# Two attention layers in one stream: weighings in two groups of six, one output cast moved, eight constants loaded later

## The diff under test

In TensorE's stream layer 0's weighings are grouped as units 0 to 5 and 6 to 11 in place of three times four. The first group comes after score unit 7; the second keeps its place between layer 1's score units 1 and 2. The second half of value tile 4 and the turn of the row maxima move ahead of score unit 6, value tile 5's first half behind unit 9, and the first half of layer 1's key tile 0 ahead of layer 1's first score. ScalarE casts the first output half ahead of layer 1's exponentials, takes value tile 4 and the row maxima one exponential earlier, and layer 1's exponentials 0 and 1 wait for weighings 6 and 7 of layer 0. In the queue of SyncE four of the eight `bvp` loads and the four `low_rows` loads move behind the gathers.

```diff
-            for j in range(4):
-                for rows in (32 * j, 32 * j + 16):
-                    sp.dma_start(bvp[rows:rows + 16, :], bv[j]).then_inc(const_in, 16)
-            with nc.allow_non_contiguous_dma(reason="64 single numbers, once"):
+            def load_bv(first):
                 for j in range(4):
-                    sp.dma_start(low_rows[32 * j + 16:32 * j + 32, :], ones[0:16, 0:1]).then_inc(const_in, 16)
+                    sp.dma_start(bvp[32 * j + first:32 * j + first + 16, :], bv[j]).then_inc(const_in, 16)
+
+            load_bv(0)
...
             load_w1(1, wq1)
             load_x(1)
+            load_bv(16)
+            with nc.allow_non_contiguous_dma(reason="64 single numbers, once"):
+                for j in range(4):
+                    sp.dma_start(low_rows[32 * j + 16:32 * j + 32, :], ones[0:16, 0:1]).then_inc(const_in, 16)
             rows0(0)
...
                 def w0(u):
                     if n is not None:
-                        for i in range(u, u + 4):
+                        for i in range(u, u + 6):
                             weigh(0, i, n)
...
                 s0(5)
-                w0(0)
-                s0(6)
                 v1(4, 1)
                 if b is not None:
                     transpose_max1(b)
+                s0(6)
                 s0(7)
-                v1(5, 0)
+                w0(0)
+                s0(8)
+                s0(9)
                 if m is not None:
                     transpose_x(0, m)
-                s0(8)
-                s0(9)
-                w0(4)
+                v1(5, 0)
                 s0(10)
                 s0(11)
                 if b is None:
                     queries0(m)
                 v1(5, 1)
+                k1(0, (0,))
                 s1(0)
                 s1(1)
-                w0(8)
+                w0(6)
 
                 s1(2)
-                k1(0, (0,))
                 s1(3)
...
                 if u >= NPROB:
                     act.wait_ge(prob_used[layer], b * 12 + u - NPROB + 1)
+                elif layer == 1 and u < 2 and b < LAST:
+                    act.wait_ge(prob_used[0], b * 12 + 12 + NPROB + u + 1)
...
-                    if u == 6 and b is not None:
+                    if u == 5 and b is not None:
                         values1(4, b)
                         row_max1(b)
...
                 if b is not None:
                     values1(5, b)
+                if b is not None and n is not None:
+                    output0(0, n)
...
-                    if n is not None and u in (2, 3):
-                        if b is None and u == 3:
-                            key_tile0(0, m)
-                            key_tile0(1, m)
-                        output0(u - 2, n)
-                        if b is None and u == 3:
-                            w1_part(2)
+                    if b is None and u == 2:
+                        output0(0, n)
+                        key_tile0(0, m)
+                        key_tile0(1, m)
+                    if n is not None and u == 3:
+                        output0(1, n)
+                    if b is None and u == 3:
+                        w1_part(2)
```

## The program it belongs to

```python
def _L0_xattn_ref(x, context, Wq, bq, Wk, bk, Wv, bv, Wo, bo, ln_gamma, ln_beta):
    xn = layer_norm(x, ln_gamma, ln_beta)
    q = xn @ bit_quant(Wq).T + bq
    k = context @ bit_quant(Wk).T + bk
    v = context @ bit_quant(Wv).T + bv
    ...
    probs = jax.nn.softmax(jnp.einsum('bqhd,bkhd->bhqk', q, k) * SCALE, axis=-1)
    out = jnp.einsum('bhqk,bkhd->bqhd', probs, v).reshape(B, T, C)
    return residual + (out @ bit_quant(Wo).T + bo)

def _L1_xattn_ref(hidden_states, key_value_states, wq, wk, wv, wo, norm_w):
    normed = hidden_states * jax.lax.rsqrt(var + EPS) * norm_w
    q, k, v = split_heads(normed @ wq), split_heads(key_value_states @ wk), split_heads(key_value_states @ wv)
    attn = jax.nn.softmax(jnp.einsum('bhqd,bhkd->bhqk', q, k), axis=-1)
    ctx = jnp.einsum('bhqk,bhkd->bhqd', attn, v)
    return hidden_states + ctx.transpose(0, 2, 1, 3).reshape(b, q_len, 1024) @ wo
```

## Baseline

| | before |
|---|---|
| median of three runs | 1529.82 us |
| profiled execution | 1529.84 us |
| its span | 1528.0 us |
| granted TensorE clock, mean | 0.993 |
| busy PE, PEld | 97%, 69% |
| busy DVE, ACT, POOL | 71%, 73%, 60% |
| chain that ended last, PE's share | 95% |

### Profiler output for the unedited kernel

How to read it: one execution, slowest core, us unless ns; L and a number is a source line. 1 busy time by engine, 2 the same in 40 slices (tenths; PEclk the granted TensorE clock), 3 DMA queues, 4 the chain that set the end, 5 groups by cost and what they waited for, 6 DMA issues and landing times.

```text
span 1528.0 us, 50721 instructions
## 1 busy us (share of the span) xinstructions
PE 1487.3 (97%) x20548; PEld 1060.5 (69%) x20548; DVE 1078.0 (71%) x2787; ACT 1116.9 (73%) x2501; POOL 920.4 (60%) x1036
## 2 busy tenths in 40 slices
PE   4799999999999999999999999999999999999997
PEld 2477667777667777667777667777667777667765
DVE  7676777676777676777676777676777676777653
ACT  4577777777777777777777777777777777777773
POOL 4366656656656665656656656666656656656643
PEclk9899999999999999999999999999999999999999
DMA  6533343333343333343333343332343333343211
GB/s 150 139 69 67 61 80 75 66 72 66 61 80 74 67 72 68 60 80 74 67 72 66 62 80 73 68 72 64 64 80 73 68 72 67 60 81 72 56 33 33
DMA packets 167208, 109.34 MB, mean 72 GB/s; under 512 B 82058, under 2 KB 166146, under 8 KB 166978
## 3 DMA queue, kind: packets, MB, share of 16 engines
q1 hardware_dynamic: 166978, 106.12, 34.0%
HBM read 21.32 MB, written 3.67 MB: 16 GB/s over the span
## 4 chain that ended last, share of the span: by engine, by line
PE 95%; DVE 2%; ACT 1%; issue 1%; DMA 0%; POOL 0%; POOLq 0%; ACTq 0%
PE proj L545 16%; PE proj L531 16%; PE ops L643 12%; PE proj L678 6%; PE sps L617 6%; PE sps L612 6%; PE ops L636 5%; PE proj L557 5%; PE sps L618 5%; PE mps L479 3%; PE mps L573 3%; PE proj L496 2%; PE mps L586 2%; PE sps L586 1%; PE ops L496 1%; PE proj L664 1%
## 5 line engine op out<-in xcount | busy, mean ns | idle before, releaser
L1386 POOL TENSOR_TENSOR KA<-k,KA 64x375 f16<-64x375 f32 x512 | 470.4, 919 | 318.4 <-ACT k L889 290.9
L946 ACT ACTIVATE prob<-sps 128x448 f32<-128x448 f32 (+1 forms) x768 | 396.7, 548 | 71.2 <-PE sps L612 38.4
L888 ACT ACTIVATE KA<-proj 64x375 f16<-64x375 f32 x512 | 244.8, 478 | 150.3 <-PE proj L531 147.2
L1162 DVE TENSOR_REDUCE mx<-mps 112x1 f32<-112x375 f32 x512 | 255.9, 541 | 118.8 <-PE mps L586 65.7
L1162 DVE TENSOR_REDUCE mx<-sps 112x1 f32<-112x375 f32 x448 | 222.7, 539 | 19.8 <-PE sps L586 19.8
L643 PE MATMUL ops<-V,prob 128*64 128x65 f32 (+3 forms) x6144 | 199.8, 221 | 0.0
L643 PEld LDWEIGHTS ops<-V,prob 128*64 128x64 f32 (+3 forms) x6144 | 186.5, 130 | 14.0 <-issue 6.3
L617 PE MATMUL sps<-qA,KA 128*128 128x112 f16 x1536 | 192.8, 214 | 3.5 <-DMA qB<-mT 2.4
L618 PE MATMUL sps<-qB,KB 128*128 128x112 f16 x1536 | 191.8, 214 | 0.0
L617 PEld LDWEIGHTS sps<-qA,KA 128*128 128x128 f16 x1536 | 146.8, 98 | 38.8 <-issue 14.0
L531 PE MATMUL proj<-ctxh,wh 128*128 128x375 f16 x512 | 167.3, 327 | 0.5 <-ACT k L889 0.5
(11 more groups left out here) (139 smaller groups left out, 3209.8 us busy)
## 6 DMA issues: line engine op xcount, KB each, us to landing
KB<-KA SPq DMA_DIRECT2D x64, 384.0 KB, 5.6
qA<-qh SPq DMA_DIRECT2D x128, 112.0 KB, 2.5
K<-kh SPq DMA_DIRECT2D x64, 192.0 KB, 5.1
ctx<-in_ctxT SPq DMA_DIRECT2D x32, 375.0 KB, 5.8
q<-qh SPq DMA_DIRECT2D x64, 112.0 KB, 3.0
KR<-kh SPq DMA_DIRECT2D x128, 48.0 KB, 2.0
K<-kl SPq DMA_DIRECT2D x32, 192.0 KB, 5.0
x<-in_x SPq DMA_DIRECT2D x32, 112.0 KB, 2.2
```

The costliest lines, as they stand in the source:

```text
L888: nc.scalar.activation(KA[r, 2 * t + half, 0:S], bank[r, 0:S], ACT.Copy)
L946: nc.scalar.activation(prob[0:rows, u % NPROB, :], sps[0:rows, u % 2, 0:G], ACT.Exp, scale=SCALE1 if layer else SCALE0).then_inc(exp_done[ ...
L1162: nc.vector.tensor_reduce(mx[layer][0:T, at:at + 1], bank, AX.X, ALU.max).then_inc(max_done[layer], 1)
L1386: nc.gpsimd.tensor_tensor(out, a, hi, ALU.subtract).then_inc(done, 1)
```

## On the chip

New time over old: 1.0051, so slower.

The changed kernel takes 1537.37 us (median of five runs, 1536.25 to 1538.62) against 1529.82 us before, a ratio of 1.0051 with a 95% interval of 1.0038 to 1.0065. It is slower by about 7.6 us. The profiled execution has a span of 1536.8 us.

The account below looks back on a forecast made before the run. TensorE, never idle mid-run, was taken as the bound, over 31 batches of about 45.9 us; about +0.2 us a batch (+6 us) and -1 us at the start stood behind a forecast of 1534 us, between 1521 and 1541.

Parts of the forecast that it names:

- The saving of one change into quarter tiles: TensorE, layer 0's weighings: one of three changes into quarter tiles is shed, about 0.26 us a batch, 8 us in all.
- 0.75 us of streaming: Layer 0's weighings: the part of four units' 0.91 us explained by sixteen matmuls, four quarter tiles at once, at half pace.
- The wait for exponential 5 of layer 0: Layer 0's score unit 7 follows unit 6 without a weighing between and waits for exponential 5: 0.18 us lost.
- The wait at layer 1's score unit 7: TensorE arrives 5.60 us after the last weighings, the chain without slack takes 5.98: about 0.4 us of waiting.
- The sum: Per middle batch: -0.26 + 0.18 + 0.4, less some 0.1, so about +0.2 us, +6 us overall.
- rounding: Some 0.1 us subtracted from the batch's added terms to reach about +0.2 us.
- +6 and -1: +6 us from about +0.2 us in each batch, and -1 us from row scores beginning earlier.
- The cast moved forward: ScalarE's earlier output cast doesn't shorten the chain behind the last weighings, as ScalarE waits there for VectorE anyway.
- The start: Eight issues (about 4.4 us) leave the row gathers' way; row scores move from 23.68 to about 22.8: -1 us.

## Afterwards

### Why the prediction was right, and which terms were off

**Direction and size.** Forecast was 1534 us (1521 to 1541), slower by 4 us; measured were 1537.37 us, slower by 7.6 us. The main cause is a chain behind layer 0's last weighings: VectorE normalises the second half of the result, ScalarE casts it, and then ScalarE does exponential 4 of layer 1, the eviction of its key tile 0 and exponential 5, for which layer 1's score unit 7 waits. Unit 7 starts 6.08 us after the weighings' end both before and after the change, so whatever delays the weighings delays the batch. The change moved 0.48 us of key matmuls from behind the weighings to ahead of them and lost 0.19 us more in front, and with what it shed they end 0.31 us later in each batch. With exponential 4 put ahead of the cast, which takes one link out of the chain, and all else of the change kept, the kernel took 1530.45 us. With the key half put back and the rest kept it took 1533.06 us. With the key half moved alone in the kernel before it took 1540.34 us.

**The saving of one change into quarter tiles** was put at 0.26 us a batch. Six units take 1.30 us to the next score and four take 0.91, so a unit is 0.195 us and a group has a fixed 0.13 us, with 0.10 us ahead of it: 0.23 us. The Trainium skill, TensorEngine Tiling (Array Packing), section Key Properties, says that changing the tiling mode drains TensorE. By that rule, the trace agrees: 0.23 us go with each group and not with its units. The prediction's 0.75 us of streaming don't follow from the sixteen matmuls that it names; the trace has 32 for four units, and 32 at four at once and 0.093 us give 0.75. A further 0.1 us wasn't foreseen: before, 0.31 us passed from the last value matmul to layer 1's first score, where 0.22 is plain, with exponential 10 of layer 0 ending 0.17 us ahead of that score; with the key half between them that gap is closed.

**The wait for exponential 5 of layer 0** was put at 0.18 us and measured 0.19 us.

**The wait at layer 1's score unit 7** was put at about 0.4 us and measured 0.24 us, because 0.22 us of it fell earlier, ahead of unit 4, a wait that the prediction didn't have. It comes from the shared slots: with six units in the last group, exponential 0 of layer 1 must wait for the first of their weighings. ScalarE was free at about 734.9 us and began it at 735.08, 0.53 us behind the start of the weighings, and it begins 0.53 us behind them in all four kernels with groups of six; before, that exponential began at 731.13 us, 0.26 us ahead of the last weighings. The context's high part (0.72 us) stands behind exponential 1 and holds exponential 2, for which unit 4 waits. The two gaps make 0.46 us.

**The sum** was given as +0.2 us a batch after a "rounding" of 0.1 us that no row supported. Without it the forecast's own terms give +0.32 us. The measured terms are -0.23 - 0.1 + 0.19 + 0.22 + 0.24 = +0.32 us, which is what the batch grew by (45.86 to 46.18 us), 9.9 us over 31 batches. That the two sums agree to the hundredth is luck: 0.07 us more was shed than forecast and 0.07 us more was waited. The rounding is the step that failed, and it took some 3 us off the forecast. The time stated was also 1 us below the prediction's own +6 and -1. The same terms serve the two kernels that undo a part. With exponential 4 ahead of the cast the 0.24 us goes, and +0.08 us is left, where the batch grew by 0.07. With the key half put back both waits at units 4 and 7 go, and ahead of layer 1's first score 0.28 us is lost in place of 0.09: +0.15 us, where the batch grew by 0.13.

**The cast moved forward** was said not to shorten the chain, since ScalarE waits there for VectorE anyway. That held: ScalarE idled 1.17 us ahead of the second cast, where it had idled 0.59 before. The order that mattered was that of the second cast and exponential 4.

**The start** was put at -1 us. The row scores began 1.0 us earlier, as said, but with the moved loads alone the kernel took 1527.48 us, 2.4 us less. A term that the prediction didn't have is TensorE's pace. Its matmuls of 375 columns take 0.52 us until 29.2 us in the kernel before, and 0.32 us from 23.5 us on with the loads moved. There the granted clock is 0.50 (1.2 GHz) from 20.0 to 22.7 us and 1.00 (2.4 GHz) from 24.0 on; in the kernel before the record has 1.00 all along, against these durations, so its pace is read from the durations alone. In all five profiled kernels with the loads moved the 0.32 us hold from 25.0 us at the latest. With the loads in their old place and the key half moved alone, such a matmul took 0.32 us from 24.1 to 25.1 us, 0.52 again until 29.7 (granted clock 0.50 from 27 to 29 us) and 0.32 behind that. TensorE stood idle ahead of the row scores, for 0.81 and 0.95 us, in the two kernels with the loads in their old place, and in none of the others. That this idle time is what held the clock back isn't shown, nor how much of the 1.4 us beyond the earlier start the pace accounts for.

In the whole change 1.1 us of the gain at the start is given back: layer 0's first output projection begins at 51.53 us with the loads moved alone and at 52.62 us with the whole change. The pace isn't the reason: with exponential 4 ahead of the cast the 0.32 us come by 23.8 us, and the projection still begins at 52.60. What is left is the new order of the first turn, where layer 1 isn't at work yet; which part of it wasn't tested.

**What stays open** is whether the gap ahead of unit 4 costs anything in the changed kernel itself, where unit 7 waits for the chain anyway. Where the chain is a link shorter it is part of what the batch grew by, as the sum above shows. The kernel that was to close it alone, with the context's high part behind exponential 3, took 1572.43 us, because VectorE's multiplication in the normalisation then collided with GpSimd, and gives no answer.

### What to carry to other kernels

An engine that is 97% busy with no idle time shown can still run beside a chain with 0.1 us of slack. Before moving its work, find the loop that leaves it and comes back (here weighings, normalisation, cast, exponential, eviction, exponential, score) and count the loop's length against the work between its two ends; moving work from inside that stretch to ahead of it makes the batch longer by nearly that work (0.35 of 0.48 us with the key half moved alone). And when the chain is found, reorder the other engine: one exponential taken ahead of a cast that waited anyway was worth 6.9 us, nearly the whole loss.

### What the runs showed of the hardware

- A two-input multiplication on VectorE, SBUF to SBUF (128 x 224, float32), took 0.39 us alone and 1.82 us when GpSimd's subtraction (128 x 750, 1.62 us) had begun 0.05 us ahead of it. It ended 0.25 us after GpSimd's, so it seems to have waited it out whole. In the kernel before, GpSimd's subtraction ends at 734.62 us and the multiplication starts at 734.78: they miss each other by 0.16 us. The Trainium skill, Advanced Engine Details and Errata, section Mode Summary, says that VectorE's second SBUF port is shared with GpSimd, and that GpSimd's instructions and VectorE's two-port ones block each other. The trace shows such a block here for an operation with two inputs in SBUF.
- The same shows in small in the kernel before: a multiplication of one column (112 x 1, both inputs in SBUF) took 0.16 us in the 33 cases that began with GpSimd at rest, and 0.41 us in the median of the 31 that began beside a GpSimd instruction, ending 0.02 us after it. Layer 1's normalising multiplication (112 x 256), which has one input in PSUM, took 0.42 us in both cases (66 and 62 executions).
- With eight small loads out of the way of the first gathers, TensorE's matmuls of 375 columns took 0.32 us from 23.5 us on, where they took 0.52 until 29.2 us before, and a 1.0 us earlier start was worth 2.4 us. How much of that is the pace isn't shown.
- The granted clock on record and the durations can disagree at the start of a run: in the kernel before it is 1.00 between 24 and 28 us, with the matmuls of 375 columns at 0.52 us.
